# First edge pass of a graph network: attention logits as rows of the gates' matmul

## The diff under test

The logits of the four heads become columns 96 to 99 of the gates' weights, so one matmul gives 96 gate rows and 4 logit rows. Its input xr holds in rows 64 to 127 the scalar values and in rows 0 to 63 the leaky features, which VectorE makes as the maximum of the features in PSUM and a copy scaled by 0.2 that ScalarE wrote. ScalarE keeps the four logit rows, and SyncE moves each with one SBUF to SBUF transfer to where a batch reads it, in the layout that a transpose made before. The matmul of prod[4] for the features uses its 32 rows of weights alone, and the one for the vectors is split into three parts of 32 rows.

```diff
@@ -278,8 +278,7 @@
         wX0, wX4 = part(128), part(128)
         wV = [part(32) for _ in range(3)]
         wV4 = part(96)
-        wG = part(96)
-        wLr = part(H)
+        wGL = part(96 + H)
         wUg, wUs = part(UW), part(CS + CV)
         w2col = part(8)
         l0_end = cut["at"]
...
                 for k in range(3):
-                    ld(wG[64:128, 32 * k:32 * k + 32], w["Wg"])
+                    ld(wGL[64:128, 32 * k:32 * k + 32], w["Wg"])
                 for h in range(H):
                     a = w["alpha_dot"][0, h, :].rearrange("(a o) -> a o", o=1)
-                    for r in (0, CS):
-                        ld(wLr[r + h * CS // H:r + (h + 1) * CS // H, h:h + 1], a)
+                    ld(wGL[h * CS // H:(h + 1) * CS // H, 96 + h:97 + h], a)
                 Wh, Wl = w["Wv_vlin"], w["Ws_vlin"]
 
                 for k, to in ((2, 0), (0, 1), (1, 2)):
...
@@ -912,6 +908,14 @@
                             settle(sp, 1)
                         sp.dma_start(sums[bass.ds(at[t], Q), :], rows[(T * u + t) % 8]).then_inc(rows_stored, 16)
 
+                def move(j):
+
+                    wait(sp, lg_kept, j, 0)
+                    for h in range(H):
+                        at = h * TB + T * (j.off % 8)
+                        sp.dma_start(b_stage[at:at + T, :], lgT[j.b][96 + h:97 + h, :].rearrange("o (t e) -> o t e", t=T)
+                                     ).then_inc(lg_moved.of(j), 16)
+
                 for g in range(3):
                     load(Group(0, g, 8, GE))
...
@@ -921,6 +925,8 @@
                         load(n)
                     if k.exists():
                         store(k)
+                    if j.exists():
+                        move(j)
 
                 edge_steps(sp, body)
...
@@ -1128,6 +1134,10 @@
                     if old:
                         for t, c in SUMS[8:16]:
                             combine(g, t, c)
+                    if new:
+                        wait(dve, xv_kept, j, 0)
+                        nc.vector.tensor_tensor(xr[0:64, :], ps[0:64, 2, :], xr_low[0:64, :], ALU.max).then_inc(leaky_made.sem, 1)
+                    if old:
                         wait(dve, comb, g)
                         v = ht[g.off % 8][:, :, V0:V0 + 2 * CV]
...
@@ -1186,7 +1196,9 @@
                         wait(act, spread, s)
                         wait(act, fin_step, s.back(1))
                         wait(act, late_step, s.back(1))
-                        keep(b_logit, ps[:, 7, 0:128], spread_kept)
+                        wait(act, lg_moved, g)
+                        wait(act, lg_moved, g.back(1))
+                        keep(b_logit, b_stage, spread_kept)
                         keep(b_rank, ps[:, 7, 128:256], spread_kept, -LOW)
                         keep(rank0s[:, bass.ds(s.number(TB, 1), TB)], ps[:, 7, 256:256 + TB], spread_kept)
...
@@ -1213,17 +1225,16 @@
                         keep(b_row, ps[0:1, 7, :], ends_kept)
                     if new:
                         wait(act, x_made, j)
-                        wait(act, lg_made, j.back(1))
                         wait(act, g_made, j.back(1))
                         wait(act, sg_made, j.back(1))
-                        keep(xv[64:128, :], ps[64:128, 2, :], xv_kept)
+                        wait(act, leaky_made, j.back(1))
+                        keep(xr_low[0:64, :], ps[0:64, 2, :], xv_kept, 0.2)
+                        keep(xr[64:128, :], ps[64:128, 2, :], xv_kept)
                     keep_row(k, 2)
                     if new:
-                        keep(rl[0:64, :], ps[0:64, 2, :], xv_kept)
-                        nc.scalar.activation(rl[64:128, :], ps[0:64, 2, :], ACT.Relu).then_inc(xv_kept.sem, 1)
-                        wait(act, xv_kept, j, 0)
+                        wait(act, xv_kept, j)
                         wait(act, us_made, j.back(1))
-                        nc.scalar.activation(sg[64:128, :], xv[64:128, :], ACT.Tanh, scale=0.5).then_inc(sg_made.sem, 1)
+                        nc.scalar.activation(sg[64:128, :], xr[64:128, :], ACT.Tanh, scale=0.5).then_inc(sg_made.sem, 1)
                     if s:
                         wait(act, rest_step, s)
                         wait(act, carried, s.back(1))
@@ -1234,11 +1245,11 @@
                         wait(act, g_made, j)
                         wait(act, gv_made, j.back(1))
                         nc.scalar.activation(tg[:, :], ps[0:96, 6, :], ACT.Tanh, scale=0.5).then_inc(tg_made.sem, 1)
-                        wait(act, lg_made, j)
+                        wait(act, lg_moved, j.back(2))
+                        keep(lgT[j.b][96:96 + H, :], ps[96:96 + H, 6, :], lg_kept)
                         if s:
                             wait(act, place_made, s)
                         u = j.off % 8
-                        keep(logit[:, :, T * u:T * u + T], ps[:, 2, 0:T * H].rearrange("p (t h) -> p h t", t=T), lg_kept)
                         keep(ranks_of[:, :, T * u:T * u + T],
                              e_pay[j.off % 4][:, :, RANK_AT].unsqueeze(1).broadcast_to([Q, H, T]), lg_kept)
                         wait(act, sg_made, j, 0)
...
@@ -1265,6 +1276,7 @@
                     if k == 0:
                         wait(pe, gv_made, j.back(1))
                         wait(pe, tg_made, j.back(1))
+                        wait(pe, lg_kept, j.back(1), 0)
                     elif k == 2:
                         wait(pe, f_kept, j, 1)
                     elif k == 4:
@@ -1277,7 +1289,8 @@
 
                 def scalars_terms(g):
                     wait(pe, sg_made, g)
-                    wait(pe, lg_kept, g, 0)
+                    wait(pe, leaky_made, g)
+                    wait(pe, xv_kept, g)
                     for t in range(T):
                         ins = mm(ps[:, 2, t * 96:(t + 1) * 96], sg[:, t * Q:(t + 1) * Q], wUs, start=True, stop=True)
                     ins.then_inc(us_made.sem, 1)
...
@@ -1323,7 +1336,6 @@
                     if s:
                         wait(pe, rows_kept, k.back(1))
                         wait(pe, lg_kept, g)
-                        tr(ps[:, 7, 0:128], logit_all, ident[:, :])
                         tr(ps[:, 7, 128:256], rank_all, ident[:, :])
                         mm(ps[:, 7, 256:256 + TB], first_row[:, :], rank, start=True, stop=True).then_inc(spread.sem, 1)
                     if new:
...
@@ -1364,8 +1376,11 @@
                         wait(pe, t0_made, g)
                         wait(pe, prod_made, j)
                         mm(ps[:, 2, :], wX0, prod[0], start=True, stop=False)
-                        mm(ps[:, 2, :], wX4, prod[4], start=False, stop=True).then_inc(x_made.sem, 1)
-                        mm(ps[0:96, 5, :], wV4, prod[4], start=True, stop=True)
+                        mm(ps[:, 2, :], wX4[0:32, :], prod[4][0:32, :], start=False, stop=True).then_inc(x_made.sem, 1)
+                        for p in range(3):
+                            r = 32 * p + 32
+                            mm(ps[32 * p:32 * p + 32, 5, :], wV4[r:r + 32, 32 * p:32 * p + 32], prod[4][r:r + 32, :],
+                               start=True, stop=True)
                         for p in range(3):
                             ins = mm(ps[32 * p:32 * p + 32, 5, :], wV[p], prod[1 + p], start=False, stop=True,
                                      skip_group_check=True)
@@ -1378,13 +1393,10 @@
                             mm(ps[:, 7, p:p + 1], b_into[:, p], first_row[0:1, 0:1], start=True, stop=True)
                         mm(ps[:, 7, 2:2 + H], first_row[0:1, :], b_rest[:, 1], start=True, stop=True).then_inc(carried.sem, 1)
                     if new:
-                        wait(pe, xv_kept, j, 0)
+                        wait(pe, xv_kept, j)
+                        wait(pe, leaky_made, j)
                         wait(pe, prod_made, j)
-                        mm(ps[0:96, 6, :], wG[64:128, :], xv[64:128, :], start=True, stop=True).then_inc(g_made.sem, 1)
-                        wait(pe, xv_kept, j)
-                        for t in range(T):
-                            ins = mm(ps[:, 2, t * H:(t + 1) * H], rl[:, t * Q:(t + 1) * Q], wLr, start=True, stop=True)
-                        ins.then_inc(lg_made.sem, 1)
+                        mm(ps[0:96 + H, 6, :], wGL, xr, start=True, stop=True).then_inc(g_made.sem, 1)
                     sum_rows(k, 3, s)
                     if s:
                         wait(pe, ex_ready, s)
```

More of the change, by code:

```diff
@@ L239, in build @@
         prod = [part(WE) for _ in range(5)]
-        xv = part(WE)
-        rl = part(WE)
+        xr = part(WE)
+        xr_low = part(WE)
+        lgT = [part(WE) for _ in range(2)]
+        b_stage = part(128)
         sg = part(WE)
@@ L245, in build @@
         ht = [part(T * HW).rearrange("p (t c) -> p t c", t=T) for _ in range(8)]
-        logit_all = part(H * TB)
-        logit = logit_all.rearrange("p (h t) -> p h t", h=H)
         rank_all = part(H * TB)
@@ L613, in _ @@
                 mul(wV4[64:96, :], S2)
```

(8 more changed lines are left out.)

## The program it belongs to

```python
m1_s, m1_v = _cg_tp(msg_s, msg_v, y0, y1, w1...)         # an edge's 96 scalars, 128 vectors
a = (m1_s @ W_alpha).reshape(e, H, AS_)                  # H = 4 heads, AS_ = 16
a = jnp.where(a > 0, a, 0.2 * a)                         # leaky features
a = jnp.sum(a * alpha_dot, axis=-1, keepdims=True)       # one logit a head
amax = segment_max(a, dst); ex = jnp.exp(a - amax[dst])  # softmax over each node's edges
...
val_s = m1_s @ Ws_val
val_v = jnp.einsum('ecx,cd->edx', m1_v, Wv_val)
val_v = val_v * jax.nn.sigmoid(val_s @ Wg)[..., None]    # the gates
val_s = jax.nn.sigmoid(val_s)
...
agg = jax.ops.segment_sum(alpha * h, dst, num_segments=n)
```

## The kernel as it stood

| what | value |
|---|---|
| time, median of 3 (lowest, highest) | 4777.38 us (4768.81, 4788.88) |
| the profiled execution, its span | 4779.15 us, 4777.4 us |
| TensorE, VectorE, ScalarE, GpSimd busy, share of the span | 78%, 64%, 43%, 53% |
| 1500 to 1900 us (in the first edge pass): TensorE, VectorE, ScalarE busy of 400 us | 369.41, 249.95, 207.96 us |
| the same stretch: granted TensorE clock | 0.94 |
| 1888 to 1898 us (a batch): TensorE busy of 10 us, clock | 6.69 us, 0.87 |
| 1898 to 1908 us (after it): the same | 9.08 us, 0.62 |
| 1908 to 1918 us: the same | 10.00 us, 1.00 |

### Its profile

How to read it: one execution, slowest core, us unless ns; L and a number is a source line. 1 busy time by engine, 2 the same in 40 slices (tenths; PEclk the granted TensorE clock), 3 DMA queues, 4 the chain that set the end, 5 groups by cost and what they waited for, 6 DMA issues and landing times. The chain is left out here.

```text
span 4777.4 us, 84160 instructions
## 1 busy us (share of the span) xinstructions
PE 3722.4 (78%) x18810; PEld 2267.0 (47%) x18810; DVE 3048.2 (64%) x7700; ACT 2062.7 (43%) x7619; POOL 2513.7 (53%) x1973
## 2 busy tenths in 40 slices
PE   2687775999999999999999982356878877178886
PEld 2466663444444444454444441234555555145554
DVE  9066663666656666665666650402988888299998
ACT  0244443555455455545555540112666666233332
POOL 0077776444444444434444412122888888378886
PEclk9999999899989999989999985556999999689988
DMA  2211111122222222222222212014999999400000
GB/s 65 75 21 21 21 21 38 43 54 54 53 54 55 52 53 54 57 49 52 55 54 53 54 34 83 26 34 107 203 199 194 201 198 196 102 9 0 0 0 17
DMA packets 403929, 323.64 MB, mean 68 GB/s; under 512 B 183715, under 2 KB 333682, under 8 KB 402431
## 3 DMA queue, kind: packets, MB, share of 16 engines
q1 hardware_dynamic: 282929, 204.55, 15.2%
q0 software_dynamic: 120752, 116.79, 13.8%
HBM read 215.37 MB, written 105.72 MB: 67 GB/s over the span
## 5 line engine op out<-in xcount | busy, mean ns | idle before, releaser
L948 POOL DMA_INDIRECT room<-src_rows,room x416 | 405.3, 974 | 988.8 <-DMA room<-in_order 713.8
L1157 ACT ACTIVATE room<-ps 128x164 f32<-128x164 f32 (+7 forms) x1105 | 431.0, 409 | 883.0 <-PE ps L1367 423.9
L1665 POOL DMA_INDIRECT aggs<-room x416 | 658.5, 1583 | 159.0 <-issue 72.9
L1002 DVE TENSOR_TENSOR room<-ps,room 128x512 f32<-128x512 f32 x520 | 328.9, 682 | 354.3 <-PE ps L1274 354.3
L948 POOL DMA_INDIRECT room<-dst_rows,room x416 | 462.3, 1111 | 140.4 <-issue 140.4
L991 DVE SCALAR_TENSOR_TENSOR room<-ps,room 128x128 f32<-128x128 f32 (+1 forms) x1664 | 452.7, 335 | 111.5 <-PE ps L1291 92.0
L723 POOL DMA_INDIRECT in_order<-room x416 | 405.1, 974 | 186.4 <-issue 114.8
L1291 PE MATMUL ps<-room 96*128 96x480 f32 x832 | 387.0, 588 | 1.4 <-DVE room L991 1.4
L1207 ACT ACTIVATE room<-ps,room 128x32 f32<-128x32 f32 (+1 forms) x1664 | 330.4, 315 | 92.0 <-PE ps L1282 92.0
L2052 ACT ACTIVATE room<-ps 128x500 f32<-128x500 f32 (+1 forms) x350 | 169.7, 500 | 366.0 <-PE ps L2100 311.6
L1778 PE MATMUL ps<-room 128*128 128x352 f32 x832 | 326.3, 475 | 0.0
(11 more groups left out here) (278 smaller groups left out, 8133.2 us busy)
## 6 DMA issues: line engine op xcount, KB each, us to landing
room<-proj_rows SPq DMA_DIRECT2D x416, 272.0 KB
sums<-room SPq DMA_DIRECT2D x416, 82.0 KB
room<-in_order SPq DMA_DIRECT2D x208, 52.0 KB, 2.0
aggs<-room SPq DMA_DIRECT2D x4, 2109.4 KB
room<-aggs SPq DMA_DIRECT2D x4, 1953.1 KB
proj_rows<-room SPq DMA_DIRECT2D x1, 7171.9 KB
in_order<-room POOLq DMA_INDIRECT x416, 2.1
room<-src_rows,room POOLq DMA_INDIRECT x416
```

What stands on the lines that cost most here:

```text
L948: nc.gpsimd.indirect_dma_start(to[b][:, t * D:(t + 1) * D], None, table, bass.IndirectOffsetOnAxis(ap=e_pay[q][:, t, c:c + 1].bitcast(I32) ...
L1002: nc.vector.tensor_tensor(by_tile(prod[k]), ps[:, at:at + 2, 256 * half:256 * half + 256].rearrange("p b (i e) -> p b i e", i=2), by_tile( ...
L1157: nc.scalar.activation(out_, in_, ACT.Copy, scale=scale).then_inc(ev.sem, 1)
L1665: nc.gpsimd.indirect_dma_start(aggs[t], bass.IndirectOffsetOnAxis(ap=m_first[k.off % 4][:, t:t + 1], axis=0), m_msg[b][:, t, :], None, com ...
```

## A guess before measuring

The prediction took a chain through TensorE, ScalarE and VectorE to set the group period, with TensorE nearly full. It summed 4777 - 36 (groups) + 110 (batch boundaries) = 4851 us, range 4735 to 4930 us.

## On the chip

Change in run time: +4.7%.

| | before | after |
|---|---|---|
| time, median (lowest, highest) of 4 runs | 4774.47 us (4768.81, 4788.88) | 5000.01 us (4996.84, 5004.43) |
| ratio to before, 95% interval | 1 | 1.0468 [1.0443, 1.0493] |
| span of the profiled execution | 4777.4 us | 4995.1 us |
| TensorE, VectorE, ScalarE busy | 78%, 64%, 43% | 75%, 62%, 41% |
| first features' matmul to last, 104 groups | 802.8 to 2815.5 us | 802.8 to 3033.1 us |

The change made the kernel 4.7% slower, and the last row places all of it: both kernels reach the first features' matmul at the same time, and the 217.6 us between the last ones are the difference of the spans (217.7 us).

What follows compares the result with a forecast made beforehand.

Steps and rivals of the forecast that it cites:

- some 36 us of gain: Plain groups of the first edge pass: about 0.35 us a group reaches the next sum, over 104 groups 36 us gained.
- 110: Batch boundaries: thirteen batches at 8.5 us each, 110 us lost.
- a chain through three engines: First edge pass: features' matmul, ScalarE's copy, gates' matmul, tanh, VectorE's gating and weighing, next sum set the 18 us period.
- the logits' 1.05 us become idle time: Each group: of the removed 1.05 us on TensorE only about 0.35 reaches the next sum, the rest becomes idle time.
- this idle time costs nothing: Each group: TensorE's added idle time was given no cost in the sum.
- half clock only behind a batch's stall: Batch boundaries: half clock after the longer idle, with VectorE's delayed scans, adds one or two us to the stall.
- the gates come 0.35 us earlier in each group: Each group: gates at 1969.5 against 1969.89, of which about 0.35 us reaches the next sum.
- 1.35 had been worked out: Ahead of the gates' matmul: ScalarE's scaled copy about 0.6, then VectorE's maximum about 0.68, from 1968.15 to 1969.5.
- the four row tiles: Matmuls of prod[4] in each group: four row tiles free somewhat less than the logit matmuls' 1.05 us on TensorE.
- each batch waits about 7 us for the transfers: Batch boundary: four transfers issued behind four serialised stores end near 1880, ScalarE copied at 1872.92; everything stalls about 7 us.
- 8.5 us lost in all: Each batch: about 7 us of stall plus one or two for VectorE's scans and half clock, 8.5 us over thirteen batches.
- four issues and a landing: SyncE's transfers at a boundary: four issues and a landing of about 2.0 us, behind stores from 1868.32 to 1876.70.

## Review

### Why the direction was right and the size wrong

The change took 5000 us where 4851 us (4735 to 4930) were forecast. By the traces 94 us were lost in plain groups (those without a batch's step), where some 36 us of gain had been forecast, and 123 us at the batches' boundaries, where 110 had been. The main cause of the measured loss, and one that the forecast left out, is TensorE's clock: the matmuls that the change removed had been filling time in which TensorE would have idled, and without them the granted clock fell to half, for a while, in four of six plain groups. Four unused matmuls of the removed size, put back behind the gates' matmul, brought 5000 down to 4913 us and those groups from 19.8 to 18.25 us: 87 of the 226 us, the largest share that a single edit gave back.

- **That a chain through three engines sets the period, and the logits' 1.05 us become idle time: right.** TensorE's wait ahead of the sum grew from 0.56 to 1.65 us, and the removed matmuls shortened no group; with the logit matmuls alone taken out of the kernel before, its groups at full clock still took 17.92 us.
- **That this idle time costs nothing: wrong, and the largest miss.** The forecast entered it as zero, and counted half clock only behind a batch's stall. At full clock TensorE was busy for 17.4 of 17.9 us in a plain group before, and for 16.6 of 18.25 us after. In a group in which it stood still for 1.65 us until 1900.36, the granted clock was 1.00 up to 1902.0, 0.50 from 1902.5 to 1905.5 and 1.00 from 1906.0 us on, its two levels, 2.4 and 1.2 GHz. Such falls came in four of the six groups, with a mean of 0.91, and each took 1.6 us more. Over 13 batches that is an estimated 13 x 4 x 1.58 = 82 us, and the unused matmuls gave back 87, with no fall left in a plain group of the middle batches. The old kernel shows it too: without its logit matmuls it did less, kept its 17.92 us at full clock, fell to 0.91 in about every other plain group, and took 4813 instead of 4784 us. The Trainium skill (TensorE: Matmul & The Clock Gate, section "What's actually happening") says that the throttled clock is the default and activity releases it; the traces agree, with 1.00 and 0.91 granted in the same groups with and without the unused matmuls. The Trainium skill, same page, section "A second HAM failure mode: psum-queue depth-cycling", tells of a kernel whose short idle times between groups of matmuls made the clock oscillate; the trace agrees, with a clock that went from 1.00 to 0.50 and back in groups with one idle time of 1.65 us.
- **That the gates come 0.35 us earlier in each group: wrong in sign, 0.32 us later.** VectorE's maximum was sized well: it ended 1.30 us after ScalarE's first copy started, where 1.35 had been worked out. But TensorE reached the gates' matmul only 1.87 us after that copy started. The forecast took it that the four row tiles, the matmuls of prod[4] cut to 32 rows of weights, free some time. They did not: the matmul of 32 x 128 and the three of 32 x 32 ran one after the other, in 1.05 and 0.99 us, where the two full matmuls before had taken 0.86 and 0.95. With the full rows back, plain groups at full clock were at 17.93 us again and the kernel at 4952 us. The Trainium skill (TensorEngine Tiling (Array Packing), section "Tiling Modes") says that changing the tiling mode drains TensorE; the trace agrees in that the first 32 x 32 weights were loaded at 1932.27, when the 32 x 128 matmul had streamed, after 0.76 us without a load, while in the kernel before, where the shape stayed, weights were loaded 0.43 us ahead of their matmul (at 1966.66 for 1967.09).
- **That each batch waits about 7 us for the transfers, 8.5 us lost in all: right in size, in part by luck.** ScalarE waited 63.7 us in nine batches for them, 7.1 us each, and a boundary's two stretches took 9.9 us more. Two errors cancelled in the 7 us: four issues and a landing took 4.0 us (2.57 and about 1.5) instead of some 3.3, and the four stores ahead of them 7.27 instead of 8.38 us. Nor was the wait the whole cause. With the transfers ahead of the stores the kernel took 4951.6 us, only 48 less where 13 x 7.1 = 92 us of waiting had been: behind that wait VectorE was late as well, by 4.8 us at the start of a batch against 2.9 before. And the scans, held behind the maximum, kept TensorE waiting 3.65 us for the carry, against 1.86. With the scans back in front, 24 us more were gained.

With the unused matmuls, the early transfers, the full rows and the scans in front, the kernel took 4810.7 us, 0.7% over the kernel before: 189 of the 226 us are accounted for by these four together. The single gains, 87, 48, 48 and 24 us, add up to more; undoing the row tiles also spared 16 of the 46 falls of the clock in plain groups, which the unused matmuls alone had removed already. The rest lies in the first stretch of each boundary, 26.5 us against 24.0. It goes with VectorE's later start in each batch, whose own cause stays open; ScalarE's copies behind the transfers, 0.8 us later than before, may have a part in it.

### What to carry to other kernels

Before taking work off an engine, see what that engine does with the time. If the chain runs through others, TensorE gains an idle gap and no time, and the gap can cost more than the work did: here 1.05 us less work in each group brought falls of the clock worth 87 us. Transfers that a queue issues behind serialised stores wait for those stores, so the reader's distance is measured from the last store: here ScalarE waited 7.1 us a batch, and 1.7 us once they were issued first. And a matmul cut into a smaller tile shape can pay for the change of shape: of these tiles only the three of one shape, 32 x 32, overlapped.

### What was not expected of the hardware

- Useless work made the kernel faster, 5000.0 to 4913.4 us, and leaving out work made the older one slower, ratio 1.0052 [1.0033, 1.0072].
- With an idle time of 1.65 us in each 18.25 us, 40 of the 60 plain groups in the middle batches had a fall of the clock; with 0.56 us in 17.93 us, in the kernel before, one of 60 had. Idle times of 1.45 us, in the old kernel without logit matmuls, came with falls in 25 of 60.
- Six passes of the 32 x 32 matmuls took 0.99 us together, about as long as the two passes of one 128-row matmul in the same place (0.95 us), but the 32 x 128 matmul ahead of them did not overlap with them.
- Four SBUF to SBUF transfers of 2 KB each took SyncE 2.57 us to issue; one took 0.58 us in the median, longer than the 0.41 us of the load of 52 KB.
